# The sums behind the last attention in a fused attention and mixture-of-experts kernel: own buffers, plain gathers, VectorE adds, stores from ScalarE's queue

### What does this kernel compute?

```python
x = x + _layernorm(attention(_layernorm(x)))          # Wq, Wk, Wv, Wo, rope
xf = _layernorm(x)
shared_out = jax.nn.silu(xf @ sw1) * (xf @ sw3) @ sw2
s = jax.nn.sigmoid(xf @ router_w.T)
topk_idx = top_k(s + router_bias, 2); gates = s_sel / s_sel.sum()
h = gelu(jnp.einsum('nd,edh->neh', xf, ew1))
y = jnp.einsum('neh,ehd->ned', h, ew2)
routed_out = jnp.einsum('ned,ne->nd', y, comb)        # comb holds two gates per token
x = x + _layernorm(shared_out + routed_out)
```

### Which lines change?

The sums from `LATE_SUMS` (21) on get buffers of their own. The shared output is loaded into one of eight buffers (the two of `shd`, the three thirds of `kS`, the two of `rope`, and `xin`), the residual into one of three (`x1d`, `x1`, `tok`), and the two gathered expert rows into one of three pairs in `vaug`, `oT` and `hid`. The gathers are plain ones, and VectorE adds both halves to the loaded shared output. VectorE, not GpSimd, adds the residual of these sums too, in an item `LNF3` that stands after the next sum's `LNF2`, and ScalarE's queue starts the store. The loads of these sums wait for the buffer's previous use only. Besides, the items of all five lists in `ORDER` are permuted (SyncE's is shown; on the others some items move by a few places).

```diff
@@ -82,27 +82,27 @@
     "SP": (
-        "CL E0 E1 E2 REP0 E3 E4 XA1-1 E5 LNF1 MT1 E6 E7 LNC2 E8 E9 DS1+1 XR-1 REP1 E10 E11 MT0 PF LNF2 E12 "
-        "E13 E14 E15").split(),
+        "CL LNC2 E0 REP0 E1 E2 E3 E4 E5 MT1 E6 LNF1 E7 XA1-1 XR-1 E8 DS1+1 E9 REP1 E10 E11 E12 MT0 E13 PF "
+        "LNF2 E14 E15").split(),
     "PE": (
-        "A26 V1 A27 W2 C6 C7 XT0 E0 C8 A28 XT1 W3 XA0-1 C9 RT C10 E1 XA1-1 A29 S0 C11 E2 W4 A30 E3 RK C12 W5 "
...
@@ -237,6 +237,26 @@
 X_SLOT, X_BEFORE = slots_in_turn(4, 5)
 
+LATE_SUMS = min([n for at in SUMMED if at > NB for n in SUMMED[at]], default=NB)
+
+
+def sum_slots(early, late):
+
+    used, out, last, before = {}, [], {}, []
+    for n in range(NB):
+        k = n % early if n < LATE_SUMS else (n - LATE_SUMS) % late
+        used[k] = used.get(k, 0) + 1
+        out.append((k, used[k]))
+        before.append(last.get(k))
+        last[k] = n
+    return out, before
+
+
+S_SLOT, S_BEFORE = sum_slots(2, 8)
+R_SLOT, R_BEFORE = sum_slots(1, 3)
+G_SLOT = [(n - LATE_SUMS) % 3 for n in range(NB)]
+
+
 def sums_in_turn(sums):
 
     out = []
@@ -244,7 +264,8 @@
         for c in sums[(k + 1 if k else 0):k + 2]:
             out += [f"{word}_{c}" for word in ("CL", "GY0", "GY1", "GY2", "GY3")]
         out += [f"LNF1_{m}", f"LNF2_{m}"]
-    return out
+        out += [f"LNF3_{q}" for q in sums[max(k - 1, 0):k]]
+    return out + [f"LNF3_{q}" for q in sums[-1:]]
 
 def between(tiles, others):
@@ -456,6 +477,26 @@
             return qS[:, :, :, :].rearrange("p a b c -> p (a b c)").bitcast(F32)[:, (k - 4) * 2 * ROW:(k - 3) * 2 * ROW
                                                                                ].rearrange("p (u d) -> p u d", u=2)
 
+        def sum_at(n):
+            k = S_SLOT[n][0]
+            if k < 2:
+                return shd[:, k, :, :]
+            if k < 5:
+                return flat(kS[:, k - 2, :, :]).bitcast(F32).rearrange("p (t d) -> p t d", t=NT)
+            if k < 7:
+                return flat(rope[:, k - 5, :, :]).rearrange("p (t d) -> p t d", t=NT)
+            return xin[:, :, :]
+
+        def residual_at(n):
+            return (x1d, x1, tok)[R_SLOT[n][0]][:, :, :]
+
+        def gathered_at(n, k):
+            if G_SLOT[n] < 2:
+                of = vaug[:, G_SLOT[n], 2 * k:2 * k + 2, :, :].rearrange("p a b c -> p (a b c)")
+            else:
+                of = flat((oT, hid)[k][:, :, :])
+            return of.rearrange("p (t d) -> p t d", t=NT)
+
         def weights_at(t):
             k = W_SLOT[t][0]
             if k < 3:
@@ -492,7 +533,7 @@
         sh_kept = sem("sh_kept")
         rep_done = [sem("rep_done0"), sem("rep_done1")]
         m_loaded = [sem("m_loaded0"), sem("m_loaded1")]
-        stored = [sem("stored0"), sem("stored1")]
+        stored = [sem(f"stored{k}") for k in range(8)]
         filled = [sem(f"filled{b}") for b in range(3)]
         emptied = [sem(f"emptied{b}") for b in range(3)]
         scores_full = sem("scores_full")
@@ -531,9 +572,11 @@
         y_out = [sem("y_out0"), sem("y_out1")]
         eh_hi_made = sem("eh_hi_made")
         eh_lo_made = sem("eh_lo_made")
-        x1_back = sem("x1_back")
-        back_in = [sem("back_in0"), sem("back_in1")]
+        x1_back = [sem(f"x1_back{k}") for k in range(3)]
+        back_in = [sem(f"back_in{k}") for k in range(8)]
         gath = [sem("gath0"), sem("gath1")]
+        late_gath = [sem(f"late_gath{k}") for k in range(6)]
+        added, half_added = sem("added"), sem("half_added")
         A_, O_, C_, F_ = range(4)
 
         REP = 12 * 16
...
@@ -647,24 +690,33 @@
                             sp.dma_start(wexp[to], wbuf[:, (e - 1) % 3, :]).then_inc(ew_out[(e - 1) % 3], 16)
                 elif item[:2] == "CL":
                     n = number(item)
-                    if n >= 2:
-                        sp.wait_ge(stored[n % 2], 16 * (n // 2))
-                    if n == 0:
-                        sp.wait_ge(sh_kept, 16 * (HI[0] + 1))
-                        sp.wait_ge(x1_kept, 16 * (HI[0] + 1))
-                    elif n in LO:
+                    if S_BEFORE[n] is not None:
+                        k, nth = S_SLOT[S_BEFORE[n]]
+                        sp.wait_ge(stored[k], 16 * nth)
+                    elif 2 <= S_SLOT[n][0] < 5:
+                        sp.wait_ge(scoresT_full, NA * NB)
+                    elif S_SLOT[n][0] < 7 and n >= LATE_SUMS:
+                        sp.wait_ge(rope_lo, 4 * NB)
+                    elif n >= LATE_SUMS:
+                        wait_emptied(sp, SEQS[NB - 1], "XA1")
+                    if n == 0 or n in LO:
                         sp.wait_ge(sh_kept, 16 * (HI[GROUP_OF[n]] + 1))
                         sp.wait_ge(x1_kept, 16 * (HI[GROUP_OF[n]] + 1))
-                    sp.dma_start(flat(shd[:, n % 2, :, :]), shs[n]).then_inc(back_in[n % 2], 16)
+                    sp.dma_start(sum_at(n), shs[n].rearrange("p (t d) -> p t d", t=NT)
+                                 ).then_inc(back_in[S_SLOT[n][0]], 16)
                 elif item[:4] == "LNF1":
                     n = number(item)
-                    if n:
-                        sp.wait_ge(y_ready, n)
-                    sp.dma_start(flat(x1d[:, :, :]), x1s[n]).then_inc(x1_back, 16)
-                elif item[:4] == "LNF2":
+                    if R_BEFORE[n] is not None:
+                        sp.wait_ge(y_ready, R_BEFORE[n] + 1)
+                    elif R_SLOT[n][0]:
+                        sp.wait_ge(x1_kept, 16 * NB)
+                        sp.wait_ge(xr_lo, NB)
+                    sp.dma_start(residual_at(n), x1s[n].rearrange("p (t d) -> p t d", t=NT)
+                                 ).then_inc(x1_back[R_SLOT[n][0]], 16)
+                elif item[:4] == "LNF2" and number(item) < LATE_SUMS:
                     n = number(item)
                     sp.wait_ge(y_ready, n + 1)
-                    sp.dma_start(seq_rows(out, n), shd[:, n % 2, :, :]).then_inc(stored[n % 2], 16)
+                    sp.dma_start(seq_rows(out, n), sum_at(n)).then_inc(stored[S_SLOT[n][0]], 16)
                 if item[:2] == "ED":
                     t = number(item)
                     wait_emptied(sp, s, item)
@@ -954,8 +1007,12 @@
                     f = F_ + n % 2
                     act.wait_ge(rstd_ready[f], 2 * (n // 2) + 2)
                     for t in range(NT):
-                        A(shd[:, n % 2, t, :], shd[:, n % 2, t, :], ACT.Identity, scale=rstd[:, f, t:t + 1],
+                        A(sum_at(n)[:, t, :], sum_at(n)[:, t, :], ACT.Identity, scale=rstd[:, f, t:t + 1],
                           bias=shift[:, f, t:t + 1]).then_inc(applied[f], 1)
+                elif item[:4] == "LNF3":
+                    n = number(item)
+                    act.wait_ge(y_ready, n + 1)
+                    act.dma_start(seq_rows(out, n), sum_at(n)).then_inc(stored[S_SLOT[n][0]], 16)
                 elif item == "XT0":
                     wait_filled(act, s, item)
                     wait_emptied(act, s, "WO1")
@@ -1112,6 +1169,8 @@
                     k = "AOCF".index(item[2])
                     if k == F_:
                         n = number(item)
+                        if n >= LATE_SUMS and n >= 2:
+                            pool.wait_ge(applied[F_ + n % 2], NT * (n // 2))
                         norm_scale(F_ + n % 2, n // 2)
                     else:
                         norm_scale(k, s.n)
@@ -1124,10 +1183,10 @@
                     pool.wait_ge(xr_hi, s.count(1, 1))
                     split = xr[:, :, 0:D].bitcast(F16)
                     TT(split[:, :, D:2 * D], tok[:, :, :], split[:, :, 0:D], ALU.subtract).then_inc(xr_lo, 1)
-                elif item[:4] == "LNF2":
+                elif item[:4] == "LNF2" and number(item) < LATE_SUMS:
                     n = number(item)
                     pool.wait_ge(applied[F_ + n % 2], NT * (n // 2 + 1))
-                    pool.wait_ge(x1_back, 16 * (n + 1))
+                    pool.wait_ge(x1_back[0], 16 * (n + 1))
                     TT(flat(shd[:, n % 2, :, :]), flat(shd[:, n % 2, :, :]), flat(x1d[:, :, :]), ALU.add
                        ).then_inc(y_ready, 1)
                 elif item[:2] == "SH":
@@ -1179,13 +1238,31 @@
                             out=xs, out_offset=bass.IndirectOffsetOnAxis(
                                 ap=slots[:, c % 2, k * NT + t:k * NT + t + 1], axis=0),
                             in_=xr[:, t, :], in_offset=None).then_inc(scat, 16)
+                elif item[:2] == "GY" and number(item) >= LATE_SUMS:
+                    n, g, q = number(item), GROUP_OF[number(item)], G_SLOT[number(item)]
+                    k, half = divmod(int(item[2]), 2)
+                    if item[2] == "0":
+                        pool.wait_ge(tab_step, TST * (g + 1))
+                        wait_y_out(pool, g)
+                        if n - 3 >= LATE_SUMS:
+                            pool.wait_ge(added, n - 2 - LATE_SUMS)
+                        elif q < 2:
```

(62 more changed lines are left out.)

### Where does the old version spend its time?

One profiled execution on the slowest core, in us unless ns is written; L12 is line 12 of the kernel. 1 busy time (PEld: TensorE's weight loads), 2 busy tenths in 40 slices (PEclk: granted clock), 3 DMA queues, 4 the chain that ended last, 5 costly groups with the idle time before them and its releaser, 6 DMA issues. The chain is left out here.

```text
span 3411.4 us, 63128 instructions
## 1 busy us (share of the span) xinstructions
PE 2949.0 (86%) x21952; PEld 1433.0 (42%) x21952; DVE 2553.0 (75%) x5316; ACT 2333.5 (68%) x3058; POOL 1979.1 (58%) x2097
## 2 busy tenths in 40 slices
PE   3788889999999999999999999999999999984630
PEld 1223334444444444444444444444444444443420
DVE  6789988888788887888788888888788877631111
ACT  0455557877788877887788877887788778862430
POOL 4144434545466666766666656666676666664455
PEclk7889999999999999999999999999999999996865
DMA  3123224443455555555654445554655454455863
GB/s 104 38 76 106 69 69 142 123 124 101 132 139 139 151 146 153 157 154 146 173 153 139 136 144 142 153 162 131 175 160 156 128 153 140 136 152 163 237 160 88
DMA packets 232155, 464.78 MB, mean 136 GB/s; under 512 B 35488, under 2 KB 120352, under 8 KB 230816
## 3 DMA queue, kind: packets, MB, share of 16 engines
q1 hardware_dynamic: 182256, 390.85, 37.9%
q0 software_dynamic: 49152, 67.27, 9.7%
q10 hardware_dynamic: 432, 2.63, 0.2%
HBM read 270.42 MB, written 155.66 MB: 125 GB/s over the span
## 5 line engine op out<-in xcount | busy, mean ns | idle before, releaser
L1538 DVE TENSOR_REDUCE negm<-psum 128x2 f32<-128x1024 f32 x1024 | 1235.0, 1221 | 256.8 <-PE psum L774 242.1
L1040 ACT ACTIVATE probs<-psum 128x1024 f32<-128x1024 f32 x1024 | 1034.6, 1025 | 526.8 <-PE psum L788 518.3
L801 PE MATMUL psum<-probs,vaug 128*32 128x512 f32 x4096 | 559.4, 617 | 1.0 <-ACT probs L1040 0.9
L1192 POOL DMA_INDIRECT shd<-ys,places x256 | 400.0, 1562 | 193.8 <-DMA shd<-shs 78.0
L774 PE MATMUL psum<-kS,qS 48*128 48x512 f16 x2048 | 394.9, 395 | 98.2 <-DVE negm L1538 87.7
L788 PE MATMUL psum<-qS,kS 50*128 50x512 f16 x2048 | 388.7, 387 | 33.4 <-DVE negm L1538 18.0
L1178 POOL DMA_INDIRECT xs<-xr,slots x256 | 256.3, 1001 | 179.0 <-DVE xr L1501 110.4
L1144 POOL CAST eh_h<-gel 128x512 f16<-128x512 f32 x161 | 102.3, 636 | 323.3 <-ACT gel L1019 322.7
L774 PEld LDWEIGHTS psum<-kS,qS 48*128 48x128 f16 x2048 | 96.5, 93 | 456.4 <-DVE negm L1538 210.0
L1106 POOL TENSOR_TENSOR rstd<-veps,minus_half 128x4 f32<-128x4 f32 x128 | 135.6, 1059 | 248.1 <-DVE veps L1220 248.0
L717 PE MATMUL psum<-xT,wbuf 128*128 128x256 f16 x1932 | 242.2, 276 | 17.2 <-DMA wbuf<-wexp 17.0
(11 more groups left out here) (186 smaller groups left out, 6167.8 us busy)
## 6 DMA issues: line engine op xcount, KB each, us to landing
wbuf<-wexp SPq DMA_DIRECT2D x161, 512.0 KB, 4.7
ys<-yt SPq DMA_DIRECT2D x184, 256.0 KB, 3.1
xt<-xs SPq DMA_DIRECT2D x161, 257.0 KB, 4.1
xs<-xs SPq DMA_DIRECT2D x64, 257.0 KB, 3.4
xin<-x_dram SPq DMA_DIRECT2D x32, 512.0 KB
qS<-rot_h SPq DMA_DIRECT2D x256, 64.0 KB
kS<-rot_h SPq DMA_DIRECT2D x256, 64.0 KB
x<-x_dram SPq DMA_DIRECT2D x32, 512.0 KB, 6.7
```

The source lines that it names most:

```text
L801: last = mm(pv[32 * j:32 * j + 32, :], vaug[:, s.n % 2, kt, 4 * g + j, :], probs[:, n % 2, j, :], start=(kt == 0), stop=(kt == 3))
L1040: A(flat(probs[:, n % 2, 2 * p:2 * p + 2, :]), pair(("C", s.n, m)), ACT.Exp, scale=SM).then_inc(exp_done, 1)
L1192: nc.gpsimd.indirect_dma_start(out=shd[:, n % 2, t, :], out_offset=None, in_=ys[g], in_offset=bass.IndirectOffsetOnAxis(ap=places[:, n, k ...
L1538: V.tensor_reduce(negm[:, qt, :, j], pair(("A", seq, n)).rearrange("p (a b) -> p a b", b=L), axis=AX.X, op=ALU.max, negate=True).then_inc( ...
```

### How long did it take before?

| | |
|---|---|
| time, median of 3 | 3405.32 us (3399.08 to 3405.84) |
| profiled execution | 3413.2 us, span 3411.4 us |
| busy share of the span | PE 86%, DVE 75%, ACT 68%, POOL 58% |
| gathers of the sums, L1192 | 256 in all, 88 of them from 2965.8 us on |
| DMA share, 3100 to 3150, to 3200, to 3250, to 3300 | 0.46, 0.84, 0.72, 0.71 |
| the same, 3300 to 3350, 3350 to 3412 | 0.44, 0.38 |
| PE busy in 3100 to 3150, to 3200, to 3250, to 3300 | 11.88, 35.95, 24.90, 23.12 us |
| granted PE clock in the same four | 0.60, 0.89, 0.76, 0.80 |

### What happened to the run time?

The edit saved 1.8% of the run time.

| kernel | time, median | ratio to before, 95% |
|---|---|---|
| before | 3405.6 us | |
| changed | 3343.0 us (3339.9 to 3344.7) | 0.9816 (0.9801 to 0.9832) |

The changed kernel is faster by 62.6 us. The profiled execution has a span of 3341.8 us against 3411.4; that of the kernel before took 3413.2 us, 7.6 above its median, so the two profiles stand 7 us further apart than the medians.

The account below looks back on a forecast made before the run. GpSimd was taken to bound the stretch behind attention. Savings of 56 us behind the last tile's store, 20 from TensorE's stop and 20 between the tiles, about 95 us, gave 3310; predicted 3312 us, between 3275 and 3352.

Parts of the forecast that it names:

- the permuted lists: In the item lists of all five engines: the reordering was taken as worth nothing.
- the stretch behind the attention: After about 3050 us: GpSimd's stops nearly all go, saving about 95 us, 56 of them behind the last tile's store.
- The gathers alone: Behind the last tile's store: 32 gathers of about 1.3 us with their gaps, 42 us, plus 4 us of norm scaling.
- landing, adds, norm and store: At the end, behind the last tile's store: some 18 us, within the 64 us forecast there instead of 120.
- TensorE's long stop: Ahead of the last tile's store: the 38.1 us TensorE waits for ScalarE's xT lose about 20 us.
- the sums between the tiles: Seven sums between the tiles lose more stops, but the DMA engines are 0.71 to 0.84 busy, so only 20 us.
- A lengthening of the frames: In attention: permuted lists lengthen 32 frames by 3 us or more, eating the 95 us, giving 3415 us; slower had chance 0.03.
- why GpSimd waits for the shared output: Behind attention: a buffer must first be normed, added, stored and loaded again; the change removes nearly all such stops.

### Why was the prediction right in direction and range, and where its steps were off?

**The main cause.** The largest part of the gain comes from the gathers of the nine late sums, those that run behind attention, which no longer add into the sum's buffer. With adding gathers put back and all else as changed, the kernel took 3407.0 us (3398.4 to 3413.2) against 3343.0 us with plain ones. From the last residual add of attention to the end that is 340.9 us against 282.9, and 375.8 in the kernel before. Of these 58.0 us, 34.4 come with the two waits that an adding gather needs: plain gathers that wait for the shared output and, in their second half, for the first half took 317.3 us there. The other 23.6 us go with the adding gather itself, which holds GpSimd 1.54 us where a plain one takes 0.95; whether the transfers behind it add to that was not measured apart.

The remaining 34.9 us of the 92.9 come with the rest of the change, and no run takes them apart; up to 7 us of them may be the profiled execution of the kernel before, which was 7.6 us over its median. Own buffers are a part of it only while gathers add: with plain gathers and the old number of buffers the time was 3345.4 us. The stores from ScalarE's queue are worth nothing with plain gathers (3344.8 us without them). VectorE's residual add was never put back on GpSimd alone, so its share is open. That the kernel with adding gathers takes the time of the kernel before (3405.6 us) is a coincidence of two amounts: its last residual add of attention starts 26 us later, 3061.5 against 3035.6, mostly through the permuted lists.

The Trainium skill says in "DMA: Bandwidth & Descriptors", section "Rules for kernel authors", that an accumulating DMA reads its destination and writes it later with nothing to hold the bytes in between, so one should wait for the earlier DMA's semaphore. That is why such gathers carry both waits. The runs here show only what the waits cost; none shows an addition lost.

**Right: the stretch behind the attention.** The prediction took 95 us off it, 56 behind the last tile's store and 40 ahead of it. The profiles show 93: 50.9 behind (119.9 to 69.0 us) and 42.1 ahead (255.9 to 213.9). The gathers alone came out near the estimate: with their gaps, 32 of them took 49.7 us from the first start to the last end, with 4 us of norm scaling in between, where 42 and 4 had been set; landing, adds, norm and store took 15.6 us where 18 had been set. A term was left out: the first gather starts 3.7 us after the last tile's store, as it must wait for those rows to land. Together that is 69.0 us where 64 had been forecast. Ahead of the store, TensorE's busy time fell too, from 138.8 to 128.8 us, while its granted clock rose from 0.77 to 0.85; the prediction had no term for it.

**Off: TensorE's long stop.** TensorE stood still for 38.1 us ahead of the tiles, behind the first late sum. The stop was said to lose 20 us; it lost 13, and 25.0 are left. The gathers of that sum do start early, at 3117.8 us, but the shared output still comes late, and VectorE waits for it. VectorE's timeline in the changed kernel:

```profile
3138.47 2.55 DVE L1616 TENSOR_TENSOR shd<-shd,vaug 128x1024 f32<-128x1024 f32 x2 [34.42 <-DMA shd<-shs]
```

The load was started on SyncE's queue at 3130.7 us, behind tile loads and behind the store of the sum that had the same buffer. Loading the first late sum into one of the free buffers wasn't tried. For the sums between the tiles, of which the prediction counted seven where there are five with that of the long stop, 20 us had been set; the rest of that stretch gained 29.0. So the 42.1 us came out near the 40 forecast with both terms off, the one too large and the other too small, which is luck.

**Wrong: the permuted lists, taken as worth nothing.** They cost 19 us. With the lists of before in the changed kernel it took 3324.2 us (3318.9 to 3333.4) against 3343.0 (3339.9 to 3344.7), and an ordinary frame of attention had 91.05 us instead of 92.05 again. A lengthening of the frames was named as the way in which the time could end on the other side, but at 3 us a frame (32 times 3 us are 96, so about 3406 us, and not the 3415 given). It was far less: in the middle of the run each ordinary frame is 1.0 us longer, the first frame of a new group of four is 2.4 shorter and the one behind it 4.2 longer, some 4 us for a group. This step alone accounts for most of the 31 us between the 3312 us forecast and the 3343.0 measured. The measured gain is thus 81 us from the sums (3405.6 to 3324.2) less 19 us from the lists.

**Half right: why GpSimd waits for the shared output.** The prediction held that GpSimd stops for the shared output because a buffer must first be normed, added, stored and loaded again. Behind the last tile the kernel before does just that. In its timelines of SyncE and GpSimd the store of one sum, the load into the same buffer and the next gather follow one another:

```profile
3341.07 0.34 SPq L667 DMA_DIRECT2D out_dram<-shd  x1
3343.71 0.32 SPq L658 DMA_DIRECT2D shd<-shs  x1
```

```profile
3338.71 2.34 POOL L1131 TENSOR_TENSOR shd<-shd,x1d 128x1024 f32<-128x1024 f32 x1 [2.19 <-ACT shd L957]
3348.04 1.62 POOL L1192 DMA_INDIRECT shd<-ys,places  x1 [6.99 <-DMA shd<-shs]
```

With adding gathers but eight buffers, the gathers of that sum wait for nothing of the kind, and the end is 91.2 us instead of 119.9 (VectorE's residual add is in this difference too):

```profile
3353.11 1.61 POOL L1251 DMA_INDIRECT xin<-ys,places  x1 [0.56 <-issue]
```

Between the tiles own buffers are not enough: two waits of 30.5 us in all were left there for buffers long free, since SyncE's queue starts those loads only between tile loads (one was started at 3228.7 us, directly behind a tile load for which the queue had stood for 14 us). What the prediction missed is that plain gathers do away with both kinds of wait, as they don't need what is loaded. With plain gathers, only the two old buffers for the shared output and one for the residual, the kernel took 3345.4 us, and the stretch behind attention 282.2 us against 282.9. Of the items that the change lists, more buffers and the stores begun from ScalarE's queue (from SyncE's, 3344.8 us) bring nothing once gathers are plain.

**Why the prices don't add.** On plain gathers, the wait for the load alone cost 6.3 us behind attention, the wait between halves 13.0, and both together 34.4. Behind the last tile's store the prices do add: 0.5, 11.9 and 12.3 us. Ahead of it they are 5.8, 1.1 and 22.1. GpSimd's slack fits this: from 3060 us on, its waits for VectorE's statistics were 91.3 us in the changed kernel, 75.5 with the wait between halves, 29.4 with the wait for the load, 22.5 with both. The first wait is paid mostly from slack, and a second one on top finds little left. Which tile is then held up, and by what, wasn't followed through; TensorE's long stop grew from 25.0 us to 35.6 with the wait for the load and to 37.8 with both.

### What carries over to other kernels?

A DMA that adds into its destination ties three things together: the load of the destination, the order of the additions, and the time to start it. Where its engine bounds the stage, gather into a separate buffer and let an engine with slack add. Price a wait by the slack that is left once all others are in, not by itself. And a change that also permutes the lists of the steady frames is two changes: time each alone, as less than 1 us per frame of some 92 us, on average, costs 19 us here, a quarter of what the other part gained. A run that takes one piece back can also land on the old time by chance; compare the stretch that the piece acts on, and not only the total.

### What did the runs show of the hardware?

- A plain indirect gather of 128 rows of 1 KB takes GpSimd 0.95 us to start, as a scatter does (1.00 us), an adding one 1.54 to 1.56 us, with 0.3 us to the next. From start to landing a plain one took 3.7 to 4.2 us in the median, by its buffer, in the changed kernel; an adding one took 4.8 in the kernel before and 3.8 to 6.1 where adding gathers were put back.
- A gather's start is longer while VectorE adds two operands in SBUF. VectorE's and then GpSimd's timeline in the changed kernel:

```profile
3286.31 1.23 DVE L1616 TENSOR_TENSOR rope<-rope,oT 128x1024 f32<-128x1024 f32 x1 [16.03 <-DMA oT<-ys,places]
3288.50 1.23 DVE L1616 TENSOR_TENSOR rope<-rope,hid 128x1024 f32<-128x1024 f32 x1 [0.96 <-DMA hid<-ys,places]
```

```profile
3285.37 0.95 POOL L1255 DMA_INDIRECT hid<-ys,places  x1 [0.30 <-issue]
3286.62 1.74 POOL L1255 DMA_INDIRECT vaug<-ys,places  x1 [0.30 <-issue]
3288.66 1.88 POOL L1255 DMA_INDIRECT vaug<-ys,places  x1 [0.30 <-issue]
3290.85 0.95 POOL L1255 DMA_INDIRECT vaug<-ys,places  x1 [0.31 <-issue]
```

  The two starts that fall into an add take 1.74 and 1.88 us, the ones beside them 0.95. The Trainium skill states in "GPSIMD Engine Reference", section "Key points", that GpSimd shares its SBUF interfaces with VectorE, with contention where VectorE's instruction has two SBUF inputs; these rows agree.
- VectorE's add of 128x1024 float32 values took 1.22 us, GpSimd's 2.35 us.
